# Mixture of experts on one core: outputs scattered with accumulation into two sums in DRAM, instead of stored by tile and gathered by token

## The chip, the cores and the metric

The kernel runs on one core of a Trainium2 chip. The metric is the device time in microseconds (us), the median over several runs; lower is better. Unless another unit is given, every time below is in microseconds. The engines are PE (matrix), DVE (vector), ACT (scalar), POOL (GpSimd) and SP (which only issues transfers here). Transfers from SP and ACT run on hardware queues (q1 and q10 in the profile), those from POOL on the software queue q0; all of them share 16 DMA engines.

## What is computed

N = 6250 tokens with 256 features go through a graph attention layer (206,250 edges), a linear attention mixer, and, on their sum, a mixture of six experts of which each token takes two. Only the last part is touched:

```python
xn = _layernorm(x)
x = x + gnn(xn, src, dst) + mix(xn)          # 6250 x 256
f = _layernorm(x)                            # features of the experts
top_w, top_i = top_k(softmax(relu(f @ router_w1 + b1) @ router_w2 + b2), 2)
g = softmax(top_w)                           # two shares for each token
h1 = relu(f @ expert_w1[e] + expert_b1[e])   # for every expert e
h2 = relu(h1 @ expert_w2[e] + expert_b2[e])
y  = h2 @ expert_w3[e] + expert_b3[e]
x = x + sum over the two chosen e of g_e * y_e
```

## The kernel before

The program has one instruction stream for each engine, written out by hand; semaphores order them (`wait_ge`), and DMAs of one stream start in its order. Its stages, on the profile's time axis:

- Up to about 2340: tables and features, then 428 batches of 4 x 128 edges (gather of rows by POOL, one-hot matmuls on PE), with the mixer beside them. Nothing of it is changed.
- Routing, 2342 to 2583: ten groups g of five blocks of 125 tokens. For a group, DVE forms the new x in place in the SBUF buffer `acc` (`rows_sum`), ACT the normalised rows `fr` (`norm_rows`), PE and DVE the router and the two chosen experts (`top_two`), DVE the two shares (`routing_weights`) and each row's position in its expert's list (`positions`). POOL and DVE build one-hot rows, and PE adds them up in `bank[5]`: a list of tokens by expert, padded to whole tiles of 256 rows. SP brings `base_d` in (`load_base`) and writes `fr` to `f_d` in DRAM (`store_rows`).
- Tiles, 2585 to 2900: TILES = 54 tiles of 256 rows (two halves of 128, SUB = 2). For tile t, POOL gathers the two halves of its rows from `f_d` into `rt` (`gather_rows`, L705), SP loads the two weight matrices of its expert (`load_weights`, L591), PE transposes (L2058) and runs three layers (L2073 twice, L2090); ACT and DVE split every operand into a high and a low part (L1009, L1016, L1029; L1670, L1677, L1684). DVE copies the third layer's result from PSUM to `yo` (`evacuate`, L1692), and SP stores it in `y_d` (`store_tile`, L597). In step c of this pipeline PE transposes tile c+1, runs layer 1 of tile c, layer 2 of tile c-1 and layer 3 of tile c-2.
- Outputs, 2900 to 3036: for each of NT = 50 blocks of 125 tokens, POOL gathers the two rows of every token from `y_d` (`gather_outputs`, L723, 100 gathers), DVE multiplies them by the shares and adds them to the token's x (L1724, L1726), which ACT has put in PSUM (L1053), and SP stores 125 rows (`store_out`).

`rows_dma` (L116, L117) writes every transfer of 125 partitions as two, of 112 and 13. `past(engine, semaphore, n)` is a wait that is left out where n is not positive. `settle` is a semaphore increment ahead of a POOL or DVE instruction.

Of the kernel before, what the change touches and what calls it, by code (L numbers as in the profile page):

```python
# [6 lines left out]
N, D, E, H, HD = 6250, 256, 206250, 4, 64  # L7
# [118 lines left out]
def gps_layer(nc, x, src, dst, gW, attn_l, attn_r, gbias, Wq, bq, Wk, bk, Wv, bv, Wo, bo, W1, b1, W2, b2,  # L126
# [11 lines left out]
    f_d = nc.dram_tensor("f_d", (N, D), fp32, kind="Internal").ap()  # L138
    y_d = nc.dram_tensor("y_d", (TILES * TS, D), fp32, kind="Internal").ap()
# [7 lines left out]
    with ctx:  # L147
# [106 lines left out]
        rt = sb("rt", [128, 2, SUB, D], fp32, experts)  # L254
# [4 lines left out]
        place2 = sb("place2", [128, NT, 2], i32, experts)  # L259
        shares = sb("shares", [P, NT, 2], fp32, experts)  # L260
# [7 lines left out]
        fr = sb("fr", [P, 2, AU, D], fp32, routing)  # L268
# [10 lines left out]
        past_e = sb("past_e", [P, NT * 2, NE - 1], fp32, routing)  # L279
        pr2 = sb("pr2", [P, NT * 2], fp32, routing)  # L280
        posa = sb("posa", [P, NT * 2], fp32, routing)
# [4 lines left out]
        col = sb("col", [128, COLS], fp32, routing)  # L286
        hota = sb("hota", [P, 2 * AU, COLS], fp32, routing)
# [14 lines left out]
        zy = sb("zy", [128, 4, 2, D], fp32, experts)  # L302
        oz = sb("oz", [P, 4, D], fp32, experts)
# [130 lines left out]
        p_ys = [sem(f"p_ys{i}") for i in range(2)]  # L434
# [14 lines left out]
        def _(sp):  # L449
# [123 lines left out]

            def store_rows(g):
                sp.wait_ge(q_act, 3 * g + 1)
                rows_dma(sp, blocks_of(f_d, g, P), fr[:, g % 2, :, :], q_fo[g % 2])
# [3 lines left out]
            load_base(1)  # L580
            for g in range(AR):
                if 0 < g and g + 1 < AR:
                    load_base(g + 1)
                store_rows(g)
# [10 lines left out]
            def store_tile(t):  # L595
                sp.wait_ge(p_o, t.n + 1)
                sp.dma_start(y_d[ds(t.n * TS, TS), :].rearrange("(s p) n -> p s n", p=128), yo[:, t.r2, :, :]  # L597
                             ).then_inc(p_ys[t.r2], 16)

# [3 lines left out]
            with sp.Fori(0, (TILES - 4) // 2) as k:  # L603
                for c in range(4, 6):
                    load_weights(tile_at(2, k, c))
                    store_tile(tile_at(2, k, c - 4))
            for t in range(TILES - 4, TILES):
                store_tile(tile_at(1, 0, t))

            def store_out(m, c):  # L610
                sp.wait_ge(p_o, TILES + m + 1)
                rows_dma(sp, out[ds(m * P, P), :], oz[:, c, :], (p_ys + q_fo)[c])

            for m in range(NT):
                store_out(m, m % 4)
            for c in range(4):
                sp.wait_ge((p_ys + q_fo)[c], (16 * (TILES // 2), 32 * (AR // 2))[c // 2] + 32 * len(range(c, NT, 4)))
# [3 lines left out]
        def _(pool):  # L621
# [52 lines left out]
            pool.memset(place2[:, :, :], 0).then_inc(s_const, 1)  # L674
            pool.iota(toki[:, :], [[P, NT]], base=0, channel_multiplier=1,
# [32 lines left out]

            for v in range(2):
                pool.wait_ge(q_fo[v], 32 * (AR // 2))  # L710
            for t in range(4):
                gather_rows(tile_at(1, 0, t))
            with pool.Fori(0, (TILES - 4) // 4) as k:
                for c in range(4, 8):
                    gather_rows(tile_at(4, k, c))
            for t in range(TILES - (TILES - 4) % 4, TILES):
                gather_rows(tile_at(1, 0, t))

            def gather_outputs(m, c):
                past(pool, p_o, TILES + m - 3 if m >= 4 else 0)  # L720
                settle(pool)
                for r in range(2):
                    pool.indirect_dma_start(zy[:, c, r, :], None, y_d,  # L723
                                            bass.IndirectOffsetOnAxis(ap=place2[:, m, r:r + 1], axis=0)
                                            ).then_inc(s_g[c], 16)

            for v in range(2):
                pool.wait_ge(p_ys[v], 16 * (TILES // 2))
            pool.wait_ge(q_tab, 2)
            for m in range(NT):  # L730
                gather_outputs(m, m % 4)
# [3 lines left out]
        def _(act):  # L735
# [220 lines left out]
            def norm_rows(g):  # L956
# [3 lines left out]
                for u in range(AU):  # L960
                    last = act.activation(fr[:, v, u, :], acc[:, (g * AU + u) * ROW:(g * AU + u) * ROW + D], ACT.Identity,
                                          bias=mw[:, v, u, 1, 5:6], scale=mw[:, v, u, 1, 1:2])
# [88 lines left out]
            def rows_to_psum(m):  # L1051
                past(act, p_o, TILES + m - 3 if m >= 4 else 0)
                act.activation(bank[4 + m % 4][0:P, 0:D], acc[:, m * ROW:m * ROW + D], ACT.Copy).then_inc(p_xh, 1)  # L1053

            act.wait_ge(p_o, TILES)
            for m in range(NT):
                rows_to_psum(m)
# [3 lines left out]
        def _(dve):  # L1061
# [482 lines left out]
            def routing_weights(g):  # L1544
                v = g % 2
                dve.wait_ge(q_exp, 2 * g + 2)
                blocks = slice(g * AU, (g + 1) * AU)
                mc(dve.tensor_scalar(mw[:, v, :, 8, 1:2], mw[:, v, :, 8, 0:1], 1.0, None, ALU.add))
                mc(dve.reciprocal(shares[:, blocks, 0:1], mw[:, v, :, 8, 1:2]))
# [590 lines left out]
```

## Time and profile before

| | us |
|---|---|
| median of 3 runs (3030.69 to 3039.77) | 3033.61 |
| the profiled execution | 3038.2 |
| its span in the profile | 3036.4 |

| engine | busy us, share of the span |
|---|---|
| PE | 2434.4 (80%) |
| DVE | 2237.3 (74%) |
| POOL | 2018.8 (66%) |
| ACT | 1447.3 (48%) |

The shares are averages over stages that are limited by different things, so the change has to be read from the last 700 us: the page's 40 slices show PE at 9 tenths or more in the tile stage and at 0 in the output stage, where POOL has 6 tenths. Issue of a DMA by SP is not counted as busy; an indirect DMA on POOL is, since POOL computes its descriptors.

### The profile page before, as it was taken

The page shows a single profiled execution, that of the slowest core. Times are in us where ns is not written, and L with a number is a line of the kernel's source. Part 1 is how long each engine was busy: PE and PEld are TensorE (multiplying, and loading weights), DVE is VectorE, ACT ScalarE, POOL GpSimd, SP SyncE. Part 2 cuts the span into 40 slices and gives each one's busy share as a digit, 9 for nine tenths or more (in the row PEclk, how much of TensorE's full clock was granted, in tenths as well). Part 3 has the DMA queues.
Part 4 walks back from the last instruction along what each step waited for, and adds up shares of the span by engine and source line. Part 5 has one row for each costly group of instructions (what it writes and reads, how often), then busy time and mean ns, then how long its engine had stood idle before and what let it go on. Part 6 is the DMA issues. An engine that isn't in the chain of part 4 may idle for free.

```text
span 3036.4 us, 70222 instructions
## 1 busy us (share of the span) xinstructions
PE 2434.4 (80%) x17568; PEld 1967.2 (65%) x17569; DVE 2237.3 (74%) x6860; ACT 1447.3 (48%) x4126; POOL 2018.8 (66%) x2045
## 2 busy tenths in 40 slices
PE   6788888878888888888898888888886567899910
PEld 4566666667677777777777776777764455799910
DVE  6677777777777777777777777777776776677733
ACT  3433333335554544555455554545542443688821
POOL 1477777777777777777777777777776486333356
PEclk8998888889999999999999999999997688999965
DMA  7544444444444444444444444444443211566645
GB/s 180 173 127 123 124 138 137 125 114 113 127 116 124 115 119 117 116 121 119 123 116 117 123 117 121 114 116 122 112 118 99 65 54 34 167 189 188 187 131 144
DMA packets 228145, 378.51 MB, mean 125 GB/s; under 512 B 49639, under 2 KB 165815, under 8 KB 227963
## 3 DMA queue, kind: packets, MB, share of 16 engines
q0 software_dynamic: 92832, 257.12, 31.7%
q1 hardware_dynamic: 122031, 106.73, 11.8%
q10 hardware_dynamic: 13100, 12.90, 1.4%
q14 instruction: 149, 1.22, 0.1%
q8 instruction: 33, 0.54, 0.1%
HBM read 330.31 MB, written 46.27 MB: 124 GB/s over the span
## 4 chain that ended last, share of the span: by engine, by line
PE 45%; issue 20%; DVE 17%; POOL 6%; ACT 6%; DVEq 3%; DMA 2%; ACTq 1%; POOLq 0%; SPq 0%
PE bank L1847 14%; PE bank L2073 5%; POOL G L660 4%; PE bank L1941 4%; PE bank L2090 3%; DVE G L1253 3%; DVE acc L1226 2%; PE bank L1872 2%; PE bank L2036 2%; PE bank L1804 2%; POOL zy L723 2%; DVE S L1213 2%; PE bank L1948 2%; PE bank L1817 2%; ACT L800 2%
## 5 line engine op out<-in xcount | busy, mean ns | idle before, releaser
L660 POOL DMA_INDIRECT G<-feat_d,idx x1712 | 1635.4, 955 | 581.7 <-issue 498.7
L1847 PE MATMUL bank<-G,S 128*125 128x260 f32 x3424 | 952.1, 425 | 143.9 <-DVE acc L1226 138.7
L1847 PEld LDWEIGHTS bank<-G,S 128*125 128x125 f32 x3424 | 668.1, 206 | 276.7 <-DVE acc L1226 156.5
L788 ACT ACTIVATE ST<-bank 125x512 bf16<-125x512 bf16 x428 | 255.6, 597 | 938.0 <-PE bank L1804 928.1
L1253 DVE TENSOR_TENSOR G<-G,bank 128x1024 f32<-128x1024 f32 x428 | 520.7, 1217 | 134.0 <-ACT bank L800 113.9
L1226 DVE TENSOR_TENSOR acc<-bank,acc 125x260 f32 x858 | 366.0, 427 | 228.9 <-issue 154.6
L1213 DVE TENSOR_SCALAR S<-iota,dstt 128x125 bf16<-128x125 f32 x1712 | 388.0, 304 | 2.6 <-issue 2.4
L792 ACT ACTIVATE S<-S 128x500 f32<-128x500 bf16 x428 | 258.9, 605 | 0.2 <-issue 0.2
L1817 PEld LDWEIGHTS bank<-nodep,ST 125*128 125x128 bf16 x5136 | 204.5, 97 | 83.9 <-issue 18.5
L705 POOL DMA_INDIRECT rt<-f_d,pidx x108 | 110.7, 1025 | 190.7 <-DVE pidx L1655 170.4
L1817 PE MATMUL bank<-nodep,ST 125*128 x5136 | 207.6, 167 | 5.2 <-issue 4.1
L1804 PEld LDWEIGHTS bank<-ident,S 128*125 128x125 bf16 x1712 | 156.2, 143 | 75.3 <-issue 62.3
L1941 PE MATMUL bank<-yT,w 128*128 128x125 f32 x1600 | 203.2, 280 | 0.0
L693 POOL TENSOR_SCALAR hota<-col,over,toki 125x300 f32<-125x300 f32 x94 | 148.8, 1595 | 73.4 <-DVE over L1569 73.4
L1948 PE MATMUL bank<-w,hT 128*125 128x256 f32 x800 | 197.1, 389 | 0.0
L1804 PE MATMUL bank<-ident,S 128*125 128x128 bf16 x1712 | 182.5, 231 | 13.1 <-DVE G L1253 7.7
L1941 PEld LDWEIGHTS bank<-yT,w 128*128 128x128 f32 x1600 | 186.8, 192 | 0.0
L800 ACT ACTIVATE bank<-arg 128x16 f32<-128x16 f32 x428 | 79.1, 185 | 165.1 <-DVE arg L1246 163.3
L1948 PEld LDWEIGHTS bank<-w,hT 128*125 128x125 f32 x800 | 142.0, 187 | 16.9
L723 POOL DMA_INDIRECT zy<-y_d,place x100 | 94.6, 946 | 57.1 <-issue 30.2
L1240 DVE TENSOR_TENSOR arg<-G,bank 128x16 f32<-128x16 f32 x428 | 69.6, 163 | 65.8 <-DMA G<-feat_d,idx 65.7
L1879 PE MATMUL bank<-vb,kb 125*128 125x129 f32 x200 | 42.6, 344 | 93.0 <-DVE kb L1307 93.0
(276 smaller groups left out, 4029.3 us busy)
## 6 DMA issues: line engine op xcount, KB each, us to landing
wr<-in_L_ffn_expert_w SPq DMA_DIRECT2D x108, 256.0 KB, 3.0
G<-feat_d,idx POOLq DMA_INDIRECT x1712
y_d<-yo SPq DMA_DIRECT2D x54, 256.0 KB
xm<-xT_d SPq DMA_DIRECT2D x100, 125.0 KB
xT_d<-xT ACTq DMA_DIRECT2D x10, 625.0 KB, 5.0
feat_d<-fe ACTq DMA_DIRECT2D x10, 568.8 KB
xin<-in_x SPq DMA_DIRECT2D x10, 560.0 KB
xr<-in_x SPq DMA_DIRECT2D x50, 112.0 KB
```

The source lines that it names most:

```text
L660: pool.indirect_dma_start(G[:, j, :], None, feat_d, bass.IndirectOffsetOnAxis(ap=idx[:, j:j + 1], axis=0)).then_inc(s_g[bt], 16)
L723: pool.indirect_dma_start(zy[:, c, r, :], None, y_d, bass.IndirectOffsetOnAxis(ap=place2[:, m, r:r + 1], axis=0)).then_inc(s_g[c], 16)
L788: act.activation(ST[0:P, par, :], turned[0:P, 0:BATCH * TE], ACT.Copy).then_inc(s_ste, 1)
L792: act.activation(S[:, ring, :, :], S16[:, ring, :, :], ACT.Copy).then_inc(s_Sf, 1)
L1213: last = dve.tensor_scalar(S16[:, ring, j, :], iota[:, :], columns[:, j:j + 1], None, ALU.is_equal)
L1226: dve.tensor_tensor(acc[:, ds(at_sum, ROW)], bank[2 + q][0:P, 0:ROW], acc[:, ds(at_sum, ROW)], ALU.add).then_inc(s_acc, 1)
L1253: dve.tensor_tensor(features, features, weights.unsqueeze(3).to_broadcast([128, BATCH, H, HD]), ALU.mult).then_inc(s_msg, 1)
L1804: last = pe.transpose(turned[0:P, j * TE:(j + 1) * TE], S16[:, ring, j, :], ident16[:, :])
L1817: last = pe.matmul(bank[1][:, j * 2 * H:(j + 1) * 2 * H], ST[0:P, par, j * TE:(j + 1) * TE], nodep[:, part, ds(at_node, 2 * H)], start=(pa ...
L1847: done = pe.matmul(bank[2 + q][0:P, 0:ROW], S[:, bt, j, :], G[:, bt * BATCH + j, :], start=(u == 0), stop=(u == PAIR - 1))
L1941: last = pe.matmul(bank[6 + half][:, c4 * P:(c4 + 1) * P], w1[:, c, f:f + 128], yT[:, c, :], start=(c == 0), stop=(c == 1))
L1948: last = pe.matmul(bank[6][0:P, 0:D], hT[:, f, :], w2[:, f, :], start=(f == 0), stop=False)
```

## The change

What it does:

1. `f_d` gets six more columns: for each token its share for each of the six experts, zero for those not chosen. `routing_weights` computes them in DVE (six instructions instead of three) and counts `q_gate`, and `store_rows` waits for it. The gathers bring the shares along (1048 bytes a row instead of 1024).
2. Two sums, `o_d[0]` and `o_d[1]`, of 6250 + 128 rows each, lie in DRAM. In the routing stage SP writes x into the first (`start_sums`) and zeros into the second, group by group.
3. In the tile stage `evacuate` multiplies each half's rows by their share (two `tensor_scalar` instead of one copy), and POOL adds half u of the tile to `o_d[u]` with an indirect DMA that accumulates (`add_rows`). Two more small copies on DVE fetch the shares (`gc`) and the destinations (`oidx`) of a tile; each has a register load from `tabi` ahead of it. Rows of padding go to the 128 spare rows. The addition of tile t to `o_d[u]` waits until that of tile t-1 has landed (`p_s[u]`).
4. `y_d`, its 54 stores, the 100 gathers, L1724, L1726 and L1053 are gone. In their place SP reads both sums in ten groups of 625 tokens into five buffers, DVE adds them (one instruction a group), and ACT stores the group in `out`.
5. The lists hold token + 1, so that 0 marks padding: the five DVE instructions that worked out `place2` go, and two new ones compute `dest`. POOL gathers five tiles ahead of its loop instead of four.

The core of the diff:

```diff
             def store_rows(g):
                 sp.wait_ge(q_act, 3 * g + 1)
+                sp.wait_ge(q_gate, g + 1)
                 rows_dma(sp, blocks_of(f_d, g, P), fr[:, g % 2, :, :], q_fo[g % 2])
...
             for g in range(AR):
                 if 0 < g and g + 1 < AR:
                     load_base(g + 1)
+                rows_dma(sp, blocks_of(o_d[1], g, P), zero[0:P, 0:D].unsqueeze(1).to_broadcast([P, AU, D]), q_oi)
+                start_sums(g)
                 store_rows(g)
...
+            def load_final(g):
+                b, again = g % len(f_in), g // len(f_in)
+                if again:
+                    sp.wait_ge(f_out[b][0], f_out[b][1] + 32 * again)
+                for h in range(2):
+                    rows_dma(sp, final[:, b, h, :, :], blocks_of(o_d[h], g, P), f_in[b][0])
+
+            sp.wait_ge(q_oi, f_out[4][1])
+            for u in range(SUB):
+                sp.wait_ge(p_s[u], s_done + 16 * TILES)
+            for g in range(AR):
+                load_final(g)
...
             def gather_rows(t):
                 pool.wait_ge(p_pay, t.n + 1)
                 past(pool, p_T, t.n - 1)
+                past(pool, p_g, t.n - 1)
...
+            def add_rows(t):
+                for u in range(SUB):
+                    pool.wait_ge(p_o, (SUB + 1) * t.n + u + 2)
+                    pool.wait_ge(p_s[u], s_done + 16 * t.n)
+                    settle(pool)
+                    pool.indirect_dma_start(o_d[u], bass.IndirectOffsetOnAxis(ap=oidx[:, t.r2, u:u + 1], axis=0),
+                                            yo[:, t.r2, u, :], None, compute_op=ALU.add).then_inc(p_s[u], 16)
...
             def rows_low(t):
+                at_expert = dve.value_load(tabi[0:1, 0, ds(t.n, 1)], min_val=0, max_val=NE - 1)
                 dve.wait_ge(p_xh, t.n + 1)
+                past(dve, p_o, (SUB + 1) * (t.n - 3))
+                dve.tensor_copy(gc[:, t.r4, :].unsqueeze(2), rt[:, t.r2, :, ds(D + at_expert, 1)]).then_inc(p_g, 1)
...
             def evacuate(t):
+                at_column = dve.value_load(tabi[0:1, 1, ds(t.n, 1)], min_val=0, max_val=COLS - SUB)
+                for u in range(SUB):
+                    dve.wait_ge(p_s[u], s_done + 16 * (t.n - 1))
+                dve.tensor_copy(oidx[:, t.r2, :], dest[:, ds(at_column, SUB)]).then_inc(p_o, 1)
                 dve.wait_ge(p_3, t.n + 1)
-                past(dve, p_ys[t.r2], 16 * t.pair)
-                dve.tensor_copy(yo[:, t.r2, :, :].rearrange("p u n -> p (u n)"), bank[3 + t.r2][:, 0:SUB * D]
-                                ).then_inc(p_o, 1)
+                dve.wait_ge(p_g, t.n + 1)
+                for u in range(SUB):
+                    dve.tensor_scalar(yo[:, t.r2, u, :], bank[3 + t.r2][:, u * D:(u + 1) * D], gc[:, t.r4, u:u + 1],
+                                      None, ALU.mult).then_inc(p_o, 1)
```

How the instructions stand on three engines. First POOL in its loop over the tiles, before: each pair of gathers waits for its row numbers (`p_pay`) and for the buffer (`p_T`).

```order
L701 REGISTER_ALU
L123 REGISTER_ALU [waits p_pay]
L705 DMA rt<-f_d,pidx 128x256 [waits p_T]
L705 DMA rt<-f_d,pidx 128x256
L701 REGISTER_ALU
L705 DMA rt<-f_d,pidx 128x256 [waits p_pay,p_T]
L705 DMA rt<-f_d,pidx 128x256
```

The same place now (`s_tg0` and `s_tg1` are the semaphores behind `p_s`):

```order
L715 REGISTER_ALU
L123 REGISTER_ALU [waits p_pay]
L720 DMA rt<-f_d,pidx 128x262 [waits p_T,p_g]
L720 DMA rt<-f_d,pidx 128x262
L726 ISA
L727 ISA [waits p_o]
L729 DMA o_d<-yo,oidx 6378x256 [waits s_tg0]
L726 REGISTER_ALU
L729 DMA o_d<-yo,oidx 6378x256 [waits p_o,s_tg1]
```

Two indirect DMAs for each tile have become four, and the gathers of the next tile stand behind the additions of this one.

DVE around the evacuation, before:

```order
L1684 TENSOR_TENSOR hs<-hid,hs 128x512 [waits p_2r]
L123 ISA [waits p_3]
L1692 COPY yo<-bank 128x512 [waits p_ys0]
L1668 REGISTER_ALU
L1670 TENSOR_TENSOR wl<-wr,wh 128x512 [waits p_1,p_wh1]
```

And now:

```order
L1702 TENSOR_TENSOR hs<-hid,hs 128x512 [waits p_2r]
L1708 ISA
L1708 TENSOR_LOAD tabi
L1708 ISA x2
L1710 ISA
L1711 ISA [waits s_tg1,s_tg0]
L1711 COPY oidx<-dest 128x2
L1715 TENSOR_SCALAR yo<-bank,gc 128x256 [waits p_g,p_3]
L1715 TENSOR_SCALAR yo<-bank,gc 128x256
L1683 REGISTER_ALU
L1685 TENSOR_TENSOR wl<-wr,wh 128x512 [waits p_1,p_wh1]
```

The evacuation has a register load, a wait for earlier additions and a copy ahead of it, and is two instructions. The copy of the shares stands, with its own register load, ahead of the low part of the rows in the same step.

SP in the routing stage, before:

```order
L117 DMA mb<-base_d 13x5x256
L116 DMA f_d<-fr 112x5x256 [waits q_act]
L117 DMA f_d<-fr 13x5x256
L116 DMA mb<-base_d 112x5x256 [waits q_xf]
L117 DMA mb<-base_d 13x5x256
```

And now:

```order
L116 DMA f_d<-fr 112x5x262 [waits q_gate,q_act]
L117 DMA f_d<-fr 13x5x262
L116 DMA mb<-base_d 112x5x256 [waits q_xf]
L117 DMA mb<-base_d 13x5x256
L116 DMA o_d<-zero 112x5x256
L117 DMA o_d<-zero 13x5x256
L116 DMA o_d<-acc 112x5x256 [waits q_xf]
L117 DMA o_d<-acc 13x5x256
```

Each group's load of `base_d` still stands right behind a store of `fr`, which has one more wait; the writes of the sums stand behind the load.

## Rows read from the trace of the kernel before

**Rows 1.** Busy us by engine, PE clock, DMA share, GB/s of two stretches

```profile
2645.00:2899.00 254.00, 253.59 (x1914) 229.49 (x1913) 183.83 (x356) 209.94 (x497) 85.72 (x84) 1.00 0.60 182
2903.00:3028.00 125.00, 0.00 (x0) 0.00 (x0) 47.36 (x98) 17.82 (x46) 94.56 (x100) 0.50 0.53 153
```

**Rows 2.** Chain that ended last, in the tiles: start, us, what

```profile
2877.06 2.88 PE bank L2073 x24
2882.60 2.87 PE bank L2073 x24
...
2900.16 2.13 DMA y_d<-yo
```

**Rows 3.** Tile view of the output gathers: ns min/median/max, first and last start

```profile
L723 POOL DMA_INDIRECT zy<-y_d,place x100: 942/946/949, 2903.1 to 3026.9; - x100
```

**Rows 4.** Timeline, end of the outputs

```profile
3031.09 0.40 SPq L117 DMA_DIRECT2D out_x<-oz  x1
```

**Rows 5.** Stretches where transfers fill the engines, columns as in rows 1

```profile
80.00:100.00 20.00, 15.20 (x82) 12.25 (x83) 11.44 (x50) 9.54 (x39) 1.96 (x2) 1.00 0.95 285
...
2347.00:2348.00 1.00, 0.00 (x0) 0.00 (x0) 1.00 (x1) 0.00 (x0) 1.00 (x1) 0.50 1.09 257
```

**Rows 6.** Tile view of the row gathers, 2640 to 2895

```profile
L705 POOL DMA_INDIRECT rt<-f_d,pidx x86: 940/947/1455, 2641.6 to 2875.1; - x86
...
DMA to landing us min/median/max: 2.7/3.5/4.8
```

**Rows 7.** Groups by line, 2645 to 2899: busy us, mean ns, idle before

```profile
L705 POOL DMA_INDIRECT rt<-f_d,pidx x84 | 85.7, 1020 | 146.7 <-DVE pidx L1655 133.7 <-issue 13.0
...
L1662 DVE COPY bc<-eb12c 128x4 f32 x44 | 7.5, 171 | 25.0 <-issue 25.0
```

**Rows 8.** Timeline of one tile: row numbers on DVE, then the gather

```profile
2750.94 0.16 DVE L1655 COPY pidx<-lists 128x2 int32 x1
...
2751.91 0.94 POOL L705 DMA_INDIRECT rt<-f_d,pidx  x1 [2.58 <-DVE pidx L1655]
```

**Rows 9.** DMA view, 2640 to 2890: packets, MB, share; issues, KB, us to landing

```profile
q1 hardware_dynamic: 36378, 35.06, 43.7%
q0 software_dynamic: 4176, 11.41, 17.3%
...
wr<-in_L_ffn_expert_w SPq DMA_DIRECT2D x88, 256.0 KB, 2.9
y_d<-yo SPq DMA_DIRECT2D x46, 256.0 KB
```

**Rows 10.** Timeline of a routing group on DVE and SP, to the next store

```profile
2504.23 0.17 DVE L1550 TENSOR_TENSOR shares<-mw,shares 125x5 f32<-125x5 f32 x1
...
2505.97 0.19 DVE L1555 TENSOR_TENSOR rk<-bank,cbase 125x30 f32<-125x30 f32 x1 [0.78 <-PE bank L2027]
...
2506.51 0.31 SPq L116 DMA_DIRECT2D f_d<-fr  x1
...
2507.40 1.39 SPq L116 DMA_DIRECT2D mb<-base_d  x1
...
2512.14 1.78 DVE L1485 SCALAR_TENSOR_TENSOR mb<-me,mb 125x1280 f32<-125x1280 f32 x1 [0.44 <-ACT me L949]
...
2520.21 0.19 DVE L1511 TENSOR_TENSOR mw<-bank,rb2r 125x30 f32<-125x30 f32 x1 [1.66 <-PE bank L2014]
...
2527.00 0.31 SPq L116 DMA_DIRECT2D f_d<-fr  x1
```

**Rows 11.** The same stretch by windows, columns as in rows 1

```profile
2512.00:2513.00 1.00, 1.00 (x6) 0.71 (x5) 0.86 (x1) 0.03 (x1) 1.00 (x2) 1.00 0.22 58
```

**Rows 12.** Timeline, from the finished lists to the first row numbers

```profile
2581.42 0.45 DVE L1641 CAST lists<-bank 128x300 int32<-128x300 f32 x1
2581.80 0.66 DVE L1643 TENSOR_TENSOR past_e<-past_e,tsum 125x500 f32<-125x500 f32 x1
...
2583.95 0.17 DVE L1655 COPY pidx<-lists 128x2 int32 x1 [0.49 <-DVE place L1646]
```

More of the change, by code:

```diff
@@ L258, in gps_layer @@
         lists = sb("lists", [128, COLS], i32, experts)
-        place2 = sb("place2", [128, NT, 2], i32, experts)
-        shares = sb("shares", [P, NT, 2], fp32, experts)
+        dest = sb("dest", [128, COLS], i32, experts)
+        spare = sb("spare", [128, 1], fp32, experts)
+        oidx = sb("oidx", [128, 2, SUB], i32, experts)
+        gc = sb("gc", [128, 4, SUB], fp32, experts)
         tri = sb("tri", [128, 128], fp32, experts)
@@ L286, in gps_layer @@
         col = sb("col", [128, COLS], fp32, routing)
+        free = sb("free", [128, COLS], fp32, routing)
         hota = sb("hota", [P, 2 * AU, COLS], fp32, routing)
@@ L433, in gps_layer @@
         p_o = sem("p_o")
-        p_ys = [sem(f"p_ys{i}") for i in range(2)]
+        p_g = sem("p_g")
+        p_s, s_done = s_tg[0:SUB], 32
+        q_gate = sem("q_gate")
+        q_oi = sem("q_oi")
+        f_in = [(q_ld[0], 32 * (AR // 2)), (q_ld[1], 32 * (AR // 2)), (q_e3, 32), (s_xr, 32 * NT), (s_xs, 32 * NT)]
+        f_out = [(q_fo[0], 32 * (AR // 2)), (q_fo[1], 32 * (AR // 2)), (s_os, 32 * NT), (s_xm, 16 * NT),
+                 (q_oi, 64 * AR + 32)]
+        final = acc[:, 0:len(f_in) * 2 * AU * D].rearrange("p (b h u n) -> p b h u n", h=2, u=AU, n=D)
         p_rt = [sem(f"p_rt{i}") for i in range(2)]
@@ L580, in _ @@
             load_base(1)
+            for o in o_d:
+                sp.dma_start(o[N:N + 128, :], zero[:, 0:D]).then_inc(q_oi, 16)
             for g in range(AR):
@@ L1049, in _, with store_final @@
                 expert_tile(1, 0, c)
[L1051 to L1057, printed above, removed]
+            def store_final(g):
+                b = g % len(f_in)
+                act.wait_ge(p_g, TILES + g + 1)
+                rows_dma(act, out[g * AU * P:(g + 1) * AU * P, :].rearrange("(u p) n -> p u n", p=P),
+                         final[:, b, 0, :, :], f_out[b][0])
+            for g in range(AR):
+                store_final(g)
+            for g in range(len(f_in)):
+                act.wait_ge(f_out[g][0], f_out[g][1] + 32 * (AR // len(f_in)))
         @block.vector
@@ L1714, in _, with add_final @@
                 expert_tile(1, 0, c)
[L1716 to L1730 removed]
+            def add_final(g):
+                b = g % len(f_in)
+                dve.wait_ge(f_in[b][0], f_in[b][1] + 64 * (g // len(f_in) + 1))
+                dve.tensor_tensor(final[:, b, 0, :, :], final[:, b, 0, :, :], final[:, b, 1, :, :], ALU.add
+                                  ).then_inc(p_g, 1)
+            for g in range(AR):
+                add_final(g)
         @block.tensor
```

110 lines of the change are left out of this document (37 added, 73 removed).

## The prediction, made before the changed kernel ran

> **What bounds the kernel now.** I read the busy time by stretches first. In the tile stage PE is busy 253.6 of 254.0 us at full clock; in the output stage PE does nothing, POOL is busy 94.6 of 125.0 and the DMA engines 53% [rows 1]. So there are two questions: what the last 137 us cost in the new form, and whether the tile stage still goes by PE.
>
> The chain of waits answers for the tiles: one and the same matmul line comes back every 5.54 us (2882.60 - 2877.06), with nothing else between [rows 2]. That is the pace of a tile, and everything that another engine adds is free as long as it fits in 5.54.
>
> The outputs go by POOL: 100 gathers of 0.946, one every 1.25 ((3026.9 - 2903.1) / 99), so with 0.30 between them [rows 3]. They start at 2903.1, after the last store of a tile has landed (issued 2900.16, 2.13 to land [rows 2]), and the span ends at 3036.4, 5.3 after the last store of outputs is issued at 3031.09 [rows 4]. No rearrangement of DVE or ACT would have shortened this; 125 us of gathers are its length.
>
> **Outputs: what goes and what comes.** Gone are the 100 gathers. What is left to move is two sums in and one out, 3 x 6.4 MB = 19.2 MB, in large transfers on the hardware queues. POOL has no part in it, so it goes by the DMA engines. Rate: a burst of such loads of `base_d` moved 257 GB/s with the engines full, and an early stretch held 285 for 20 us at a share of 0.95 [rows 5]. I take 275, so 69.8 us. Bounds: 182 GB/s, the rate of the tile stage, where the engines were not full [rows 1], gives 105.5 (+35.7); 300 (285 / 0.95) gives 64.0 (-5.8). 275 because the new stage has five buffers of 1.28 MB queued, as the full stretches had.
>
> Start and end of it. The last tile is evacuated at 2900.1 in both. POOL needs 0.8 from its release to the start of an indirect DMA (2751.91 less 2751.10 [rows 8]), so the first addition starts near 2900.6 (its half is ready earlier), the second 1.25 later, 2901.9. Landing: a gather lands 2.7 to 4.8 after issue, median 3.5 [rows 6]; I take 4.8 for an addition, which reads its destination too: 2906.7. A 256 KB load lands in 2.9 [rows 9], of which 0.9 is data at 275, so 2.0 is fixed. Then: 2906.7 + 2.0 + 69.8 + 1.8 (the sum of the last group, as long as L1485, 1.78 [rows 10]) + 5.3 (last store and exit, as now [rows 4]) = 2985.6, against 3036.4: **-50.8**. The nine other sums lie beside transfers.
>
> **Tiles: POOL.** Two indirect DMAs a tile become four. The gathers take 1.02 in the mean there, 1.455 at most [rows 6, 7]; with 0.30 of issue 1.32 each. No row shows an accumulating scatter. Nearest from below is the gather, 0.946 undisturbed [rows 6]: it too writes descriptors for 128 rows. Nearest from above is the longest gather, 1.455. By the one a tile takes POOL 2 x 1.32 + 2 x 1.25 = 5.14, which fits; by the other 2 x 1.32 + 2 x 1.755 = 6.15, +0.61 a tile, +33 for 54. Below nothing is excluded, since PE's 5.54 stays. An addition has a third address for each row, so I take a value between, 1.20, also the middle: 2.64 + 3.00 = 5.64, +0.10 a tile: +5.4, say **+6** with the first tiles, where the gather of tile 2 now also waits for a DVE copy (`gc`).
>
> **Tiles: the wait for the addition before.** Addition t starts when addition t-1 to the same sum has landed, plus 0.8 for POOL: with 3.5 the loop is 4.3, with 4.8 it is 5.6. So it hides up to a landing of 4.7, and at 4.8 it costs what POOL's own work already costs. Queued behind a waiting addition are the gathers of tile t+6; PE waits for them two steps later. Today a pair starts at 2751.91 [rows 8], about 3 into a step, and its second half has landed 1.25 + 3.5 later, 7.8 in, for a transpose at 11.1 (two steps): 3.3 of cover. A pair that first has to stand behind two additions starts some 2.5 later, which leaves 0.8; what takes it away is an addition that waits.
>
> **Tiles: DVE.** It is busy 183.8 of 254 [rows 1], so idle 1.53 of each 5.54. Added are two copies of the size of L1662 (0.17 each), two register loads, of which one stands behind a short copy as the load of L1662 does and costs the same gap, 25.0 / 44 = 0.57 [rows 7] (the other lies beside a 0.69 instruction), and some 0.2 for two half evacuations instead of one. That is 1.1 of 1.53: nothing, with 0.4 to spare. If both loads show, it is 1.7 and +0.15 a tile, +8.
>
> **Tiles: transfers.** The engines are 60% busy [rows 1]. The hardware queue holds 43.7%, of which the y stores are 46 of 134 equal transfers, 15.0%; the gathers hold 17.3% [rows 9]. Without the stores and with an addition at a gather's cost: 43.7 - 15.0 + 17.6 + 17.3 = 64%; at twice its cost, 81%. Neither is full, so I charge nothing but the long landing above.
>
> On that cost the Trainium skill, in "Collectives: The Full Stack" (Part 3, on why ReduceScatter is half of AllGather), says that a reducing transfer reads two sources and so moves data at half the rate of a copy. By that rule 81% is the figure to expect; the sum is the same by either.
>
> **Routing.** SP writes 12.8 MB more in 240 us, which is 47 us at 275 GB/s; nobody waits for it until POOL's loop begins. The edit that matters is the wait for `q_gate`. The store of `fr` is issued at 2506.51, one iteration ahead of the shares of its group, which DVE finishes one period later, and the period is 20.5 (2527.00 - 2506.51): 2504.40 (L1550) + 20.5 + three more small instructions (0.22 each) = 2525.6. So the store and the load of `base_d` behind it start 19 us later. Today that load flows until 2512.2 [rows 11], 4.8 after its issue at 2507.40; shifted, 2526.5 + 4.8 = 2531.3, and it is wanted by L1485 at 2512.14 + 20.5 = 2532.6 [rows 10]. The cover shrinks from 20 us to 1.3, and behind that DVE idles 1.66 before L1511 [rows 10]: 0. If the load came 4 us late, it would cost about 1 a group, +8. The three small instructions, 0.66, stand ahead of L1555, where DVE idles 0.78 [rows 10]: 0.
>
> **Lists.** Between the lists and the first row numbers stand 2.5 us (2581.42 to 2583.95 [rows 12]), of which L1643 and two more go, two instructions of 300 columns (0.45 each) come: **-1**.
>
> **Sum.** -50.8 - 1 + 6 = -45.8. The profiled execution took 3038.2, so 2992.4; the median of the runs shown is 4.6 below it, so the forecast of the median is 2988.
>
> **The rivals.**
> - POOL becomes the bound of the tiles: an addition takes POOL 1.455. For it: a third address for each row, and gathers that are already stretched by DVE's work beside them (1.02 against 0.946). Against: beside DVE's work the mean of the gathers rises by no more than 0.07. +33 instead of +6: 3015.
> - The landing becomes the bound, and the kernel is slower. Addition t-1 must land before addition t; the tile's pace is landing + 0.8. The gain of 51.8 is used up at +0.98 a tile over 53 tiles, from a landing of 5.7 on. At twice the gather's, 7.0, the pace is 7.8 and the cost 53 x 2.26 = 120, so 3033.6 - 52 + 120 = 3102. For it: the order is read, add, write, in a loop with weights of 512 KB a tile. Against: no gather of the stage took over 4.8 [rows 6], and a 256 KB store to DRAM landed in 2.13, a load of the same size in 2.9 [rows 2, 9], so writing to DRAM is not the slow side here.
> - The output stage does not fill the engines and runs at 182 GB/s: 2988 + 35.7 = 3024. For it: the rate of long stretches, 182 and 153, is lower than that of bursts [rows 1]. Against: in those stretches the engines were 60% and 53% busy, so it was the issuing side that set the rate.
>
> To the second rival belongs a rule of the Trainium skill, "DMA: Bandwidth & Descriptors" (Anatomy of one DMA, SWDGE path): most of a DMA's fixed cost, some 2 us, is the confirmation of the write, and it is heaviest when the target is HBM. By it an addition lands later than a gather. The trace does not agree: 2.13 for the store, 2.9 for the load.
>
> **How the numbers follow.** The forecast as worked out, tile pace 5.5 to 5.75: 0.52, with a range of its own from 2974 to 3004. POOL-bound, near 3015: 0.20. Output stage at the low rate, near 3024: 0.11. Landing-bound: 0.13, a little of it below the break-even. The rest, 0.04, is a mishap in routing or the start. The range leaves out the landing-bound case and the best end: 2972 to 3036. A measurement of this kernel tells 0.3%, 9 us, from no change. The first two cases and half of the third are faster by more; so are some of the others: 0.81. Within 0.3%: 0.05. Slower: 0.14.
>
> **What would show it.** The output stage should last about 85 us from the last tile, with a DMA share above 0.9 and no POOL. The tile stage should keep its matmul line every 5.54 to 5.75 us. If POOL's additions show 1.4 and more and no idle time, it is the first rival; if POOL idles before them for the landing of the one before, the second. In routing, L1485 should not wait for `base_d`. I am wrong if the tile takes over 6.2 us or the outputs over 105.

## The result

| | us |
|---|---|
| before, median of 19 runs | 3034.44 (3028.45 to 3041.95) |
| after, median of 19 runs | 3027.14 (3020.62 to 3031.38) |
| ratio, 95% interval | 0.9975 (0.9966 to 0.9983) |
| predicted | 2988 (2972 to 3036) |

The changed kernel is faster by 7 us (0.25%), not by 46. That is inside my range, but less than the 0.3% that I had put down as no change, to which I gave 0.05. Its profiled execution has a span of 3020.2. These rows of its trace cut the span at the same places as in before. In order they are: the first DVE instruction of routing, the first gather of a tile, the last evacuation, the last addition, the first load of the outputs, the last store. The columns are start, length, engine, and in brackets the idle time ahead and what ended it.

```profile
2337.27 0.26 DVE L1609 TENSOR_SCALAR acc<-acc 125x200 f32<-125x200 f32 x1
...
2578.79 1.05 POOL L720 DMA_INDIRECT rt<-f_d,pidx  x1 [9.65 <-DVE pidx L1670]
...
2945.51 0.88 DVE L1715 TENSOR_SCALAR yo<-bank,gc 128x256 f32<-128x256 f32 x2
...
2950.40 1.56 POOL L729 DMA_INDIRECT o_d<-yo,oidx  x1 [0.31 <-issue]
...
2954.17 0.33 SPq L116 DMA_DIRECT2D acc<-o_d  x1
...
3016.19 0.51 ACTq L117 DMA_DIRECT2D out_x<-acc  x1
```

The same places of before are these; its output stage starts at 2903.1 [rows 3].

```profile
2342.42 0.32 DVE L1589 TENSOR_SCALAR acc<-acc 125x200 f32<-125x200 f32 x1
...
2585.33 1.05 POOL L705 DMA_INDIRECT rt<-f_d,pidx  x1 [10.59 <-DVE pidx L1655]
...
2899.44 0.69 DVE L1692 COPY yo<-bank 128x512 f32<-128x512 f32 x1 [1.87 <-PE bank L2090]
```

| stretch | before | after | measured | predicted |
|---|---|---|---|---|
| up to routing (code not touched) | 2342.4 | 2337.3 | -5.1 | 0 |
| routing and lists, to the first gather | 242.9 | 241.5 | -1.4 | -1 |
| tiles, to the end of the last evacuation | 314.8 | 367.6 | +52.8 | +6 |
| from there to the first output transfer | 3.0 | 7.8 | +4.8 | +3.6 |
| outputs, to the end | 133.3 | 66.0 | -67.3 | -54.4 |
| sum | 3036.4 | 3020.2 | -16.2 | -45.8 |

The 5.1 of the first stretch is no gain: the same code ended between 2337 and 2350 in the profiled executions of this study. So the question is the tile stage. Windows of after, columns as in [rows 1] (tile stage, the outputs, and the middle of the outputs):

```profile
2640.00:2920.00 280.00, 242.94 (x1770) 213.86 (x1768) 190.86 (x463) 196.80 (x465) 228.11 (x170) 0.99 0.73 158
...
2954.00:3016.00 62.00, 0.00 (x0) 0.00 (x0) 14.93 (x10) 0.00 (x0) 0.00 (x0) 0.50 1.03 300
2956.00:3014.00 58.00, 0.00 (x0) 0.00 (x0) 13.44 (x9) 0.00 (x0) 0.00 (x0) 0.50 1.09 316
```

In the tile stage PE has gone from 99.8% busy [rows 1] to 243 of 280, and POOL, formerly 86 of 254, is busy 228 of 280; with 0.30 of issue after each of its 170 instructions that makes 279 of 280. The outputs fill the DMA engines (a share of 1 or more): 300 GB/s over 62 us, and 316 without the start and the end. One tile on POOL, and the tile transposes of PE at the same time:

```profile
2789.89 0.98 POOL L720 DMA_INDIRECT rt<-f_d,pidx  x1 [0.30 <-issue]
2791.18 1.72 POOL L729 DMA_INDIRECT o_d<-yo,oidx  x1 [0.30 <-issue]
2793.21 1.58 POOL L729 DMA_INDIRECT o_d<-yo,oidx  x1 [0.30 <-issue]
2795.09 1.02 POOL L720 DMA_INDIRECT rt<-f_d,pidx  x1 [0.30 <-issue]
2796.41 0.98 POOL L720 DMA_INDIRECT rt<-f_d,pidx  x1 [0.30 <-issue]
...
2786.41 0.65 PE L2074 MATMUL bank<-ident,rt 128*128 128x128 f32 x4 [0.70 <-DMA rt<-f_d,pidx]
2792.89 0.65 PE L2074 MATMUL bank<-ident,rt 128*128 128x128 f32 x4 [0.73 <-DMA rt<-f_d,pidx]
2799.41 0.65 PE L2074 MATMUL bank<-ident,rt 128*128 128x128 f32 x4 [0.78 <-DMA rt<-f_d,pidx]
```

POOL goes from one instruction to the next with nothing between but 0.30. Its tile is 0.98 + 1.72 + 1.58 + 1.02 + 4 x 0.30 = 6.50, PE's transposes come every 6.5 here, and each time PE waits for gathered rows. The pace is not quite even: the 40 transposes from 2640.68 to 2899.01 come every 6.62 in the mean. In before a pair of gathers waited for its row numbers instead [rows 7, 8]. Groups by line in the same 280 us (busy, mean ns, idle before):

```profile
L729 POOL DMA_INDIRECT o_d<-yo,oidx x86 | 145.3, 1690 | 26.6 <-issue 21.9 <-DMA o_d<-yo,oidx 2.1 <-PE bank L2074 1.7
L720 POOL DMA_INDIRECT rt<-f_d,pidx x84 | 84.8, 1010 | 25.6 <-issue 23.2 <-DMA o_d<-yo,oidx 2.1 <-DVE yo L1715 0.3
L2074 PE MATMUL bank<-ident,rt 128*128 128x128 f32 x168 | 27.3, 285 | 37.1 <-DMA rt<-f_d,pidx 37.0
```

An addition holds POOL for 1.69 in the mean, a gather for 1.01. But another view tells another story. This is the head of the chain of waits between 2780 and 2800:

```profile
by line: DMA o_d<-yo,oidx 78.9%; issue 21.6%; POOL o_d L729 12.0%; POOLq L726 0.7%; POOLq L451 0.6%; POOLq L737 0.5%; POOLq L123 0.4%
```

By it the tiles hang on the landing of the addition before, which was my second rival. The groups put only 2.1 us of idle time to that landing (and 2.1 more ahead of gathers), in 14 gaps none of which is over the usual 0.30. The experiments decide between the two.

### The profile page after: what moved, and what is told of

It reads as the page before. It is cut to its first block, busy times and chain, and to the rows that moved or that the text cites. A ratio compares the mean times of both kernels' runs of the same rounds, so it can differ in the third digit from the quotient of the medians.

```text
span 3020.2 us, 70893 instructions
## 1 busy us (share of the span) xinstructions
PE 2452.8 (81%) x17568; PEld 1974.4 (65%) x17569; DVE 2232.1 (74%) x6950; ACT 1428.9 (47%) x4076; POOL 2106.9 (70%) x2053
## 4 chain that ended last, share of the span: by engine, by line
PE 36%; issue 20%; DVE 18%; DMA 10%; ACT 5%; POOL 5%; DVEq 4%; SPq 2%; ACTq 1%; POOLq 0%
PE bank L1863 14%; DMA o_d<-yo,oidx 6%; POOL G L673 3%; PE bank L1957 3%; DVE G L1269 3%; DVE acc L1242 3%; PE bank L1888 2%; PE bank L1964 2%; PE bank L1820 2%; PE bank L2052 2%; DVE S L1229 2%; PE bank L1833 2%; DMA G<-feat_d,idx 1%; DVEq L1242 1%; PE bank L1895 1%
## 5 line engine op out<-in xcount | busy, mean ns | idle before, releaser
L729 POOL DMA_INDIRECT o_d<-yo,oidx x108 | 181.1, 1677 | 39.0 <-issue 26.2
L1042 ACT ACTIVATE hid<-bank,bc 128x256 f32<-128x256 f32 x216 | 91.8, 485 | 51.4 <-PE bank L2089 44.8
```

Of the source, the lines that this page charges most:

```text
L729: pool.indirect_dma_start(o_d[u], bass.IndirectOffsetOnAxis(ap=oidx[:, t.r2, u:u + 1], axis=0), yo[:, t.r2, u, :], None, compute_op=ALU.ad ...
```

## Experiments

Runs of one group shared a chip and the runs of before. In the group of experiments 1, 2, 3 and 6 before had a median of 3034.93, in that of 4, 5 and 7 one of 3038.24. Times are therefore compared by their ratio to before (after: 0.9975).

**1. Plain scatters.**

```diff
-                                            yo[:, t.r2, u, :], None, compute_op=ALU.add).then_inc(p_s[u], 16)
+                                            yo[:, t.r2, u, :], None).then_inc(p_s[u], 16)
```

> The 106 scatters of the tile stage (54 tiles, two each, less the first) stay where they are, with their waits, but write their rows instead of adding them; so a token's second row replaces its first in a sum, and the outputs are left wrong. After has a tile every 6.5 us in its steady stretch (before 5.54) and the addition holds POOL for 1.69 us, the gather for 1.02. Theory A (the adding itself is what POOL pays for): a plain scatter costs POOL about what a gather does, 1.0; POOL's tile is 2 x 1.32 + 2 x 1.3 = 5.2, PE's 5.54 is the bound again, about 3027 - 50 = 2975 us. Theory B (it is the direction, rows written to DRAM, that costs): the scatter stays at 1.6 or so, POOL's tile at 6.5, the time within 5 us of 3027. Rival C (the landing of a tile's addition holds back the next): a landing without the read comes sooner than 3.8 us, so the time falls as well, but POOL's rows for the scatters keep 1.6.

Measured 2984.9, ratio 0.9843 (0.982 to 0.9866). POOL by groups, 2640 to 2920, and then the window of 2640 to 2880:

```profile
L729 POOL DMA_INDIRECT o_d<-yo,oidx x100 | 100.0, 1000 | 54.6 <-DVE yo L1715 32.5 <-issue 21.8 <-DVE gc L1694 0.3
L720 POOL DMA_INDIRECT rt<-f_d,pidx x89 | 93.0, 1045 | 31.9 <-issue 30.6 <-DVE yo L1715 1.2
```

```profile
2640.00:2880.00 240.00, 234.75 (x1763) 211.15 (x1762) 185.72 (x462) 195.09 (x463) 171.48 (x168) 1.00 0.65 185
```

Theory A: a scatter that only writes costs POOL 1.00, what a gather costs; POOL now waits for `yo`, and 100 scatters fit where 86 additions did. It is the adding that costs 0.69 more in the mean. Theory B (1.6 for any scatter) is out, and so is C, by which POOL's rows would have kept 1.6. The time is 10 above the 2975 I expected. The tile stage, from the first gather to the first output load, is 329.4 (2591.24 to 2920.68), against 316.9 in the next run: PE is busy 234.75 of 240 us instead of 239.54, and its transposes come every 5.72 in the mean. So the plain scatters are not free either: PE waits 5.1 of the 240 us for gathered rows, where it waits 0.2 in the next run.

**2. No additions.** The waits for `p_s` on DVE and SP become waits for DVE's own evacuations (`p_o`); only SP's is shown.

```diff
-                    pool.wait_ge(p_s[u], s_done + 16 * t.n)
-                    settle(pool)
-                    pool.indirect_dma_start(o_d[u], bass.IndirectOffsetOnAxis(ap=oidx[:, t.r2, u:u + 1], axis=0),
-                                            yo[:, t.r2, u, :], None, compute_op=ALU.add).then_inc(p_s[u], 16)
...
-            for u in range(SUB):
-                sp.wait_ge(p_s[u], s_done + 16 * TILES)
+            sp.wait_ge(p_o, (SUB + 1) * TILES)
```

> Leaves out all scatters of the tile stage: the scaled rows are computed and dropped, and the outputs are read from the two sums as they were started. Everything else that the change brought (the starting of the sums during routing, oidx, the scaling on VectorE, the final reads) is there. If POOL alone made the tiles slower, a tile is back at 5.54 us, the last tile's rows leave some 3 us earlier besides (no landing to wait for), and the time is 3027 - 54 x 0.97 - 4 = about 2971 us, with the outputs stage still at 62 us and a DMA share of 1.0. If VectorE's new instructions or the earlier part of the change cost some of it, the tile stays above 5.7 us, or the routing stage is longer than before's by more than 2 us, and the time is above 2980.

Measured 2967.6, ratio 0.9786 (0.9765 to 0.9806). Its window of the tile stage, and then the transposes from the timeline:

```profile
2640.00:2880.00 240.00, 239.54 (x1811) 216.80 (x1810) 187.69 (x474) 199.93 (x474) 91.95 (x86) 1.00 0.55 142
```

```profile
2783.62 0.60 PE L2068 MATMUL bank<-ident,rt 128*128 128x128 f32 x4
2789.15 0.60 PE L2068 MATMUL bank<-ident,rt 128*128 128x128 f32 x4
2794.68 0.62 PE L2068 MATMUL bank<-ident,rt 128*128 128x128 f32 x4
```

PE is saturated again. A tile comes every 5.53 in these rows and every 5.58 in the mean, where before had 5.54. The stage lasts 316.9 to the first output load (2585.42 to 2902.32), against 317.8 in before (2585.33 to 2903.1). Before, though, waited 3.0 there for its last store; to the end of the last evacuation it is 316.8 (2902.24) against 314.8. So DVE's new instructions, the wider gathers and the rest of the change cost the tiles some 2 us. The 58 us more that after takes up to its first output load (375.4) are the additions.

**3. Four sums**, so that an addition, and DVE's copy of the destinations, wait for the landing of the tile before last.

```diff
-                    pool.wait_ge(p_s[u], s_done + 16 * t.n)
+                    pool.wait_ge(p_s[u][t.r2], s_done + 16 * t.pair)
...
-                    pool.indirect_dma_start(o_d[u], bass.IndirectOffsetOnAxis(ap=oidx[:, t.r2, u:u + 1], axis=0),
+                    pool.indirect_dma_start(o_d[u + SUB * t.r2], bass.IndirectOffsetOnAxis(ap=oidx[:, t.r2, u:u + 1], axis=0),
```

> Four sums, two for even and two for odd tiles, so that an addition waits for the landing of the tile before last instead of the last one; the final reads only two of the four (the outputs lack the odd tiles), so that the outputs stage does the same transfers as in after. By the theory that POOL's own time is the bound, the steady tile stays at 6.5 us; only the last five tiles, which in after have no gathers between them and wait for landings (idle 1.1 us before an addition), come at 2 x 2.0 = 4.0 instead of 4.8, some 3 us less: 3024 us. By the rival that the landing of the previous addition (3.8 us and more) is the bound, the tile falls to the next limit below, and the time to under 2990 us.

Measured 3028.1, ratio 0.9976 (0.9963 to 0.9989): nothing. The 3 us that I expected from the last five tiles are not seen; they would be within the interval, which is 8 us wide. POOL by groups, 2640 to 2920, and then, from the view of the DMA queues, the median time from issue to landing:

```profile
L730 POOL DMA_INDIRECT o_d<-yo,oidx x86 | 144.6, 1681 | 26.2 <-issue 25.9 <-DVE yo L1716 0.3
```

```profile
o_d<-yo,oidx POOLq DMA_INDIRECT x80, 4.7
```

No addition waits for a landing any more, there are still 86 in 280 us, and the time is the same. So the landing that the chain named for 78.9% did not bound the tiles. An addition lands 4.7 after its issue, and POOL is back at the same sum only some 6.5 after it.

**4. Half of each.** `compute_op` only for u = 0.

```diff
-                                            yo[:, t.r2, u, :], None, compute_op=ALU.add).then_inc(p_s[u], 16)
+                                            yo[:, t.r2, u, :], None,
+                                            **(dict(compute_op=ALU.add) if u == 0 else {})).then_inc(p_s[u], 16)
```

> After with the addition kept for the even half of a tile (sum 0) and a plain scatter for the odd half (so sum 1 keeps only the last writer of a token, and the outputs are left wrong). It tests whether POOL's tile is the plain sum of its instructions. From after (1.01 + 0.30 a gather, 1.69 + 0.30 an addition) and from the run with plain scatters (1.00 + 0.30): 2 x 1.31 + 1.99 + 1.30 = 5.91 us a tile, above PE's 5.54; the time is 3027 - 54 x (6.5 - 5.91) = 2995 us, with POOL hardly idle and the tile transposes waiting for their rows still. If what slows the tiles is instead the landing of additions or the load on the DMA engines, half of it gone should give about the run with plain scatters, 2985 or less, with a tile at 5.6.

Measured 3000.0, ratio 0.9876 (0.9852 to 0.9899). Groups and PE's wait, 2640 to 2900, and then two pairs from the timeline (first the addition, then the plain scatter):

```profile
L729 POOL DMA_INDIRECT o_d<-yo,oidx x86 | 121.4, 1412 | 26.2 <-issue 25.0 <-DMA o_d<-yo,oidx 0.9 <-DVE gc L1695 0.3
L720 POOL DMA_INDIRECT rt<-f_d,pidx x86 | 87.3, 1015 | 26.2 <-issue 20.1 <-DVE yo L1716 4.3 <-DMA o_d<-yo,oidx 1.8
...
L2075 PE MATMUL bank<-ident,rt 128*128 128x128 f32 x172 | 28.0, 285 | 14.8 <-DMA rt<-f_d,pidx 14.3
```

```profile
2788.98 1.63 POOL L729 DMA_INDIRECT o_d<-yo,oidx  x1 [0.30 <-issue]
2790.92 1.18 POOL L729 DMA_INDIRECT o_d<-yo,oidx  x1 [0.30 <-issue]
...
2795.03 1.62 POOL L729 DMA_INDIRECT o_d<-yo,oidx  x1 [0.30 <-issue]
2796.95 1.37 POOL L729 DMA_INDIRECT o_d<-yo,oidx  x1 [0.30 <-issue]
```

43 tiles in 260 us are 6.05 a tile, and POOL's sum 2 x (1.015 + 0.30) + 2 x (1.412 + 0.30) = 6.05. The tile is the plain sum of POOL's four instructions, and it follows when one of them gets shorter. I had expected 5.91. Every addition took 1.61 to 1.64 here, less than the 1.69 of after, but a plain scatter behind an addition took 1.20 in the mean (2 x 1.41 - 1.62) and not the 1.00 of run 1.

**5. Half the bytes.** Two narrow tensors take 512 bytes a row.

```diff
-                    pool.indirect_dma_start(o_d[u], bass.IndirectOffsetOnAxis(ap=oidx[:, t.r2, u:u + 1], axis=0),
-                                            yo[:, t.r2, u, :], None, compute_op=ALU.add).then_inc(p_s[u], 16)
+                    pool.indirect_dma_start(n_d[u], bass.IndirectOffsetOnAxis(ap=oidx[:, t.r2, u:u + 1], axis=0),
+                                            yo[:, t.r2, u, 0:D // 2], None, compute_op=ALU.add).then_inc(p_s[u], 16)
```

> After with additions of the same rows, but only their first 128 of 256 elements (512 bytes instead of 1024), into two narrow tensors beside the sums; the outputs are read from the sums as started, so they lack the tiles' rows. It tests what POOL's 1.56 to 1.69 us for an addition counts. If it is work for each row (the descriptors of 128 rows that are added instead of copied), it stays at 1.56 to 1.7 and the tile at 6.5, the time within 5 us of 3027. If POOL waits on the data (queue or DMA engines, 128 KB an addition), half the bytes take it down towards the plain scatter's 1.0, and the time towards 2985.

Measured 3031.4, ratio 0.9979 (0.9966 to 0.9992). POOL's group, 2640 to 2900; then the software queue (packets, MB, share of 16 engines) in the same stretch, here, in after, and in the run with plain scatters:

```profile
L730 POOL DMA_INDIRECT n_d<-yo,oidx x79 | 132.4, 1676 | 24.1 <-issue 23.2 <-PE bank L2075 0.6 <-DVE yo L1716 0.3
```

```profile
q0 software_dynamic: 15185, 15.90, 37.9%
```

```profile
q0 software_dynamic: 14978, 20.70, 44.6%
```

```profile
q0 software_dynamic: 8640, 23.88, 36.6%
```

POOL's time does not follow the bytes: 1.68 for half of them. Nor does it hang on what else is in flight: the last addition of after, with the tiles over, still takes 1.56. What adding brings besides is packets. 180 gathers and plain scatters made 8640, 48 each; 158 gathers and additions made 14978, and with 48 for each of the 78 gathers the 80 additions have 140 each, about three times as many, in whole rows and in half rows alike. That the packets are the reason for POOL's longer time is not shown: the two go together in every run, 2.9 times the packets with 1.4 (run 4) to 1.7 times the time.

**6. Adding in place**, a version that may beat both. The first sum is the output itself, and the outputs stage is five DMAs on POOL's queue.

```diff
+    o_d[0] = out
...
+                                            yo[:, t.r2, u, :], None, compute_op=ALU.add,
+                                            **(dict(bounds_check=N - 1, oob_is_err=False) if u == 0 else {})
...
+            for u in range(SUB):
+                pool.wait_ge(p_s[u], s_done + 16 * TILES)
+            whole = [a[0:N, :].rearrange("r n -> (r n)").rearrange("(r n) -> r n", n=2000) for a in (out, o_d[1])]
+            for c in range(PARTS):
+                at = slice(c * (800 // PARTS), (c + 1) * (800 // PARTS))
+                pool.dma_start(whole[0][at], whole[1][at], accum_op=ALU.add, max_dma_last_dim=8000).then_inc(p_fin, 16)
```

`load_final`, `add_final` and `store_final` are gone.

> A version that may beat both. The first sum is the kernel's output itself; the padding entries of a tile, which have no row there, are skipped by a bound on the index, the second sum stays as it is. At the end nothing comes to SBUF: five DMAs on POOL's queue add the second sum to the output in DRAM, in rows of 8 KB. The tile stage is after's (6.5 us a tile; perhaps less if fewer rows are added). For the end: after moves 19.2 MB in 62 us at 300 GB/s, engines saturated. If an adding DMA costs its engines as much as two transfers of its size (12.8 MB), it takes 43 us and 3 to 5 around it: about 3027 - 15 = 3012 us. If it costs only one, 24 us: 2992. If adding is slow in itself (the additions of the tile stage have about the engine time of a gather each, but nothing shows one that saturates), 64 us or more: 3027 or slower.

Measured 2999.4, ratio 0.9889 (0.9872 to 0.9905), with run 7 the fastest kernel of this study that computes everything. Its end on POOL, then the software queue from 2962 to 2997, and the window of the middle of that stretch:

```profile
2957.38 1.55 POOL L719 DMA_INDIRECT o_d<-yo,oidx  x1 [1.20 <-issue]
2961.67 4.45 POOL L742 DMA_DIRECT2D out_x<-o_d  x5 [2.74 <-DMA o_d<-yo,oidx]
```

```profile
q0 software_dynamic: 880, 6.40, 90.2%
```

```profile
2970.00:2990.00 20.00, 0.00 (x0) 0.00 (x0) 0.00 (x0) 0.00 (x0) 0.00 (x0) 0.50 1.03 214
```

From the last landing at 2961.67 to the end of the span, 2996.9, it takes 35.2 where after takes 66.0; the tile stage is after's (377.8 against 375.4). The 6.4 MB are added at 214 GB/s, counted once, with the engines full (the 90.2% include the start and the end); after moves three times 6.4 MB at 316. I had expected 3012, an adding DMA costing as much as two transfers (43 us). For its bytes it held the engines about 1.5 times as long as the transfers of after (316 / 214). This is not the price of adding alone: these transfers go from DRAM to DRAM in rows of 8 KB, those of after between DRAM and SBUF in rows of 1 KB, and no plain copy of the first kind was run.

**7. The same in ten pieces** (`PARTS` 10).

> The in-place version with the last addition in ten DMAs of 640 KB instead of five of 1280 KB. In five, POOL issued them over 4.45 us and the DMA engines were then busy at a share of 0.9 and 218 GB/s for some 29 us. If the end is the engines' rate, only the first share starts earlier (the first DMA is described in half the time, 0.4 us less), against five more instructions: within 1 us of 2999. If the five pieces leave engines idle between them (the missing 0.1), ten make it worse or better by up to 3 us.

Measured 3004.7, ratio 0.9885 (0.9866 to 0.9905), the same as with five. The end is the rate of the engines, not the issue, which took nearly twice as long. POOL's row for the ten:

```profile
2969.04 8.47 POOL L742 DMA_DIRECT2D out_x<-o_d  x10 [2.83 <-DMA o_d<-yo,oidx]
```

To 3004.7 that is 35.7, against 35.2.

**8. Aligned rows**, on the run without additions.

```diff
-    f_d = nc.dram_tensor("f_d", (N, D + NE), fp32, kind="Internal").ap()
+    f_d = nc.dram_tensor("f_d", (N, D + 64), fp32, kind="Internal").ap()
```

and the same for `rt` and `fr`, whose new columns are set to zero.

> The run without additions, with rows of f_d, fr and rt of 320 elements (1280 bytes) instead of 262 (1048), so that every row starts at a multiple of 256 bytes; it leaves out the additions too. Question: the gathers of 1024-byte rows held the 16 DMA engines 17.3% of 250 us in before (84 gathers: 0.51 us each), those of 1048-byte rows 25.7% of 260 us (86: 0.78 us each) in the run without additions. Theory A, the start of a row costs (the Trainium skill, DMA: Bandwidth & Descriptors, How a descriptor splits into AXI transactions: a transaction starts at a multiple of 256 bytes, and what lies ahead of the data costs too): the longer rows, all aligned, take less time than the short ones, 0.51 x 1.25 = 0.64 us each or 21% of the stage. Theory B, length alone or the odd remainder of a row: 0.78 or more each, 26% or more. Nothing waits for it: the tile stays at 5.53 us and the time within 5 us of 2968.

A single execution took 2972.7. The queue from 2640 to 2900, aligned, then without the padding:

```profile
q0 software_dynamic: 4224, 14.42, 25.8%
```

```profile
q0 software_dynamic: 4208, 11.74, 25.7%
```

88 aligned gathers of 1280 bytes a row hold the engines 0.258 x 260 / 88 = 0.76 us each, 86 of 1048 bytes 0.78, those of 1024 bytes in before 0.173 x 250 / 84 = 0.51 [rows 9]. The 0.64 of theory A did not come. Nor is it length alone: 22% more bytes, aligned, took no more time. What lengthens the gathers' packets in the new kernel stays open; it may be what flows beside them, which no run here tests.

## Why the prediction was wrong, point by point

- **POOL in the tiles: the step that failed.** I bounded an addition's time on POOL by the undisturbed gather, 0.946, and the longest gather, 1.455, and took 1.20. It is 1.56 undisturbed and 1.69 in the mean. The bound "from above" was a gather too, only one that had been disturbed; it said nothing of an instruction that adds. With 1.69 the same sum gives 2 x (1.01 + 0.30) + 2 x (1.69 + 0.30) = 6.6, and the trace has 6.62 in the mean. That is +1.08 over the 5.54 of before, some 53 us for the 49 tiles that have gathers beside their additions (an estimate; the stage grew by 52.8), where I had 6. The "third address for each row" that I wrote of was the right thing to look at, and should have opened the range upward.
- **The first rival** (POOL becomes the bound) is the right mechanism with the wrong price, +33 for +52.8. The signs that I gave for it, additions of 1.4 and more and no idle time on POOL, are what the trace shows, and so is "wrong if the tile takes over 6.2". That the time fell inside my range is partly luck: the outputs came out 12.9 better than forecast and hid that much of the loss in the tiles.
- **The landing of the addition.** I took 4.8 and said that it hides. Its median is 4.7 in run 3, and it is hidden there and in the steady stretch of after. Behind the last gathers, where POOL has nothing but additions, it shows: three waits of 2.08, 1.08 and 1.00. The last addition was issued 3.77 before the first load (2950.40 to 2954.17); the last plain scatter of run 1 had 2.52 (2918.16 to 2920.68). The adding brings 1.25 more, of which 0.59 is POOL's. The Trainium skill's remark in "DMA: Bandwidth & Descriptors" (Anatomy of one DMA), that the receipt of a write weighs most of a DMA's fixed cost and is heaviest at HBM, has to be compared in a quiet stage: in before's outputs the last gather into SBUF started at 3026.86, and DVE used its rows at 3029.70, 2.84 later. The plain write to DRAM with its 2.52 is no slower, so these rows do not bear the remark out.
- **Outputs: mis-sized, and in the kernel's favour.** Of 78.9 from the landing I had 69.8 for 19.2 MB at 275 GB/s and 9.1 for the start, the last sum and the last store. Measured 66.0. From 2954 to 2956 and from 3014 to 3020 the engines are less than half busy (shares of 0.19 and 0.44); between them the rate is 316, above my upper bound of 300. At 316 the 19.2 MB take 60.8, less than the 64.0 that I had as the best case, and 5.2 are left for start and end. So 9.0 of the 12.9 are the rate, and 3.9 the fixed part.
- **The other rivals.** The landing-bound case did not come (run 3), and the outputs did not run at 182 GB/s. With five buffers the engines were full; no run with fewer tells whether that is why.
- **DVE.** I had 1.1 of new time in 1.53 idle. In run 2, which has everything but the additions, these are the rows of 2640 to 2880. L1672 there is L1662 of before [rows 7].

```profile
L1709 DVE TENSOR_SCALAR yo<-bank,gc 128x256 f32<-128x256 f32 x86 | 37.4, 475 | 0.0
L1705 DVE COPY oidx<-dest 128x2 int32 x43 | 8.0, 187 | 2.4 <-issue 1.3
L1672 DVE COPY bc<-eb12c 128x4 f32 x43 | 7.3, 170 | 12.9 <-issue 12.0
L1689 DVE COPY gc<-rt 128x2 f32 x43 | 7.3, 170 | 36.6 <-issue 36.6
```

  The new copies take 0.36, the halves 0.95 instead of 0.69 (by their mean; back to back they overlap and take 0.88), the gap ahead of `gc` is 0.85, and the gap ahead of `bc` fell from 0.57 to 0.30: 0.2 + 0.36 + 0.85 - 0.27, some 1.1. The size was right, and the result nearly so: 5.58 a tile for 5.54, 2 us in all. But there was no spare of 0.4: 0.57 of the 1.53 was the gap of a register load, of which other work filled about half. In run 2 nearly all idle time of DVE, 1.2 a tile, lies in the two gaps ahead of `gc` and `bc`. Whether more of it could be filled no run shows.
- **The DMA engines.** I expected 64% or 81%, neither full. After has 73% at the slower pace; the same work in 5.54 a tile would be some 87% (an estimate, 0.726 x 6.62 / 5.54), above both figures. That the engines are not the bound was right, as run 5 shows with 65% and the same time. An addition holds them (0.446 x 260 - 78 x 0.78) / 80 = 0.69, if a gather takes 0.78 as in run 2. For the plain scatter of run 1 the same sum gives (0.366 x 260 - 89 x 0.78) / 91 = 0.28. With before's 0.51 for a gather the two are 0.95 and 0.55. So an addition holds the engines 1.7 to 2.4 times as long as a plain scatter of the same rows. By the rule that I named from the Trainium skill, "Collectives: The Full Stack" (Part 3), a reduction reads two sources and goes at half the rate; the tile stage agrees with it as far as it can be split.
- **Routing and lists.** Predicted -1, measured -1.4 in after. The load of `base_d` came later, as worked out, but I had it flow for 4.8, with 1.3 of cover. It landed later than that, and one of my signs, that L1485 does not wait for it, failed:

```profile
2520.85 1.46 SPq L116 DMA_DIRECT2D mb<-base_d  x1
...
2528.41 1.81 DVE L1501 SCALAR_TENSOR_TENSOR mb<-me,mb 125x1280 f32<-125x1280 f32 x1 [1.77 <-DMA mb<-base_d]
...
2535.07 0.19 DVE L1527 TENSOR_TENSOR mw<-bank,rb2r 125x30 f32<-125x30 f32 x1 [0.21 <-PE bank L2030]
```

  L1501 is L1485 of before, and it waits for `base_d` in eight of the ten groups, by 0.47 to 1.83, 7.6 in all. The stage's -1.4 shows no cost of it: the idle time before L1527, 1.66 in before (L1511 [rows 10]), shrinks in turn, here to 0.21.
- **The sum with the measured sizes:** 2988 + (52.8 - 6) + (4.8 - 3.6) - (67.3 - 54.4) - 0.4 = 3023, against a median of 3027. The sizes come from one execution of each kernel, and executions of one kernel differ by more than 10 us, so the 4 are not put down to a stage.

## What to carry to other kernels

Before two indirect DMAs a tile become four, add up the queue engine's own time for them, and do not price an accumulating one by the gather beside it: here it took 1.69 against 1.01. The sum of POOL's four instructions gave the pace of the tile with additions for both halves and for one. So where no trace shows such an instruction, time one in a trace of its own before the sum is made. An upper bound has to come from something that does more work than the unknown, not from the worst case of something that does less. Where a chain of waits names a DMA and the issuing engine shows no idle time, suspect the engine, and take the wait out to see, as run 3 did. And an addition of two arrays in DRAM may be left to adding DMAs, which took 35 us here for what two loads, a sum and a store did in 66.

## What was not expected of the hardware

- Adding instead of writing costs POOL 0.59 to 0.69 more for 128 rows (1.56 against 0.97 at the end of the tiles, 1.69 against 1.00 in the mean; 0.42 where the two kinds alternate in run 4) and about three times the packets, for rows of 512 and of 1024 bytes alike.
- DMAs that add DRAM to DRAM in rows of 8 KB ran at 214 GB/s with the engines full; plain transfers of 1 KB rows between DRAM and SBUF at 316.
- Gathers of 1048 bytes a row hold the DMA engines half as long again as those of 1024 in before (0.78 against 0.51); starting every row at a multiple of 256 bytes did not bring that back.
